# When the gate and up weights of the last feed-forward block are transposed by DMA

### What is the reference?

```python
x = x + _L0_xattn_ref(_layernorm(x), ctx_2048, ctx_2048)      # 16 heads, causal
x = x + _L0_ffn_ref(_layernorm(x), gate_w, w1, w2, w3)        # 8 experts, top 2
x = x + _L1_xattn_ref(_layernorm(x), ctx_2048, Wq, bq, Wkv, bkv, Wp, bp)  # q, k, v and probabilities quantized
x = x + _L1_ffn_ref(_layernorm(x), w_gate, w_up, w_down, ln_weight)       # the tail

def bit_linear(x, w):            # in the tail: activations to 8 bits, weights to -1, 0, 1
    qx = activation_quant(x)     # per row
    qw = weight_quant(w)         # per matrix
    return einsum('bsh,oh->bso', qx, qw)
h = silu(bit_linear(x, w_gate)) * bit_linear(x, w_up)   # w_gate, w_up: 2048 x 512
return bit_linear(rms_norm(h, ln_weight), w_down)
```

### What does the change do?

The two DMA transposes of `tern_d[0]` (gate) and `tern_d[1]` (up) leave their place ahead of the second attention's tiles. The first is issued as soon as PE has transposed the last expert slot's hidden rows (`h_turned`), the second behind the combination (`moe_added`) and the first two loads of keys, ahead of the transposes of the queries. The instructions themselves, their sizes and their queue are the same.

```diff
             sp.dma_start(wq_sb, Wq.rearrange("(k p) n -> p k n", p=P)).then_inc(wq_loaded, 16)
             sp.dma_start(bq_row, bq.partition_broadcast(P)).then_inc(wq_loaded, 16)
 
+            def turn_weights(w):
+                sp.dma_start_transpose(wT[w].rearrange("p o c n -> p (o c) n"), tern_d[w]).then_inc(wT_in, 16)
+
+            sp.wait_ge(h_turned, 2 * SLOTS)
+            turn_weights(0)
+
...
             sp.wait_ge(moe_added, 3 * NT)
             load_keys(0)
             load_keys(1)
+            turn_weights(1)
             q_rows = qst_d.rearrange("h r n -> (h r) n").rearrange("(m p) n -> p m n", p=P)
...
             load_queries(1)
-            for w in range(2):
-                sp.dma_start_transpose(wT[w].rearrange("p o c n -> p (o c) n"), tern_d[w]).then_inc(wT_in, 16)
             sp.dma_start(wp_sb, Wp.rearrange("(k p) n -> p k n", p=P)).then_inc(wp_loaded, 16)
```

### What did one profiled run look like?

How to read it: one execution, slowest core, us unless ns; L and a number is a source line. 1 busy time by engine, 2 the same in 40 slices (tenths; PEclk the granted TensorE clock), 3 DMA queues, 4 the chain that set the end, 5 groups by cost and what they waited for, 6 DMA issues and landing times.

```text
span 1580.7 us, 24025 instructions
## 1 busy us (share of the span) xinstructions
PE 1310.6 (83%) x8549; PEld 768.5 (49%) x8596; DVE 1212.1 (77%) x1799; ACT 997.3 (63%) x1291; POOL 335.0 (21%) x317
## 2 busy tenths in 40 slices
PE   8992888888865799999999997655777777779886
PEld 3441455555534566666666664313343444444333
DVE  6998899999976655555666664876999999984963
ACT  5775788888853455544455551335889888882574
POOL 1113200000004444445552004001112111110440
PEclk9996999999987899999999999766888778779998
DMA  8996455445344899999999975399887789783001
GB/s 293 288 288 164 94 114 133 121 117 122 79 167 190 327 416 417 414 417 418 415 415 403 354 273 173 65 204 212 174 170 171 162 164 177 164 145 96 1 1 53
DMA packets 453868, 338.65 MB, mean 214 GB/s; under 512 B 367464, under 2 KB 369512, under 8 KB 453136
## 3 DMA queue, kind: packets, MB, share of 16 engines
q1 hardware_dynamic: 439488, 291.31, 63.6%
q0 software_dynamic: 9920, 37.75, 6.3%
q10 hardware_dynamic: 4368, 8.39, 1.4%
HBM read 205.86 MB, written 38.01 MB: 154 GB/s over the span
## 4 chain that ended last, share of the span: by engine, by line
PE 37%; DVE 29%; issue 16%; DMA 7%; ACT 5%; POOL 3%; SPq 2%; POOLq 0%; DVEq 0%; ACTq 0%
DVE arena L2066 12%; PE scores L1137 8%; DMA arena<-in_L_ffn_w 5%; PE bank L1169 4%; PE scores L1236 4%; PE bank L1019 4%; PE scores L1003 2%; DVE arena L1836 2%; PE bank L1283 2%; DVE arena L1822 2%; PE scores L1002 2%; ACT arena L1480 2%; PE scores L1265 1%; PE bank L1381 1%; POOL xs_d L861 1%
## 5 line engine op out<-in xcount | busy, mean ns | idle before, releaser
L2066 DVE TENSOR_SCALAR_CACHE_REDUCE arena<-scores,arena 128x1024 f32<-128x1024 f32 x256 | 314.4, 1279 | 45.2 <-PE scores L1236 44.3
L1920 DVE TENSOR_TENSOR wlo<-raw,whi 128x2048 fp32r<-128x2048 f32 x92 | 219.8, 2409 | 157.8 <-ACT whi L1531 157.8
L1610 ACT ACTIVATE arena<-arena 128x2048 int16<-128x2048 f32 x128 | 273.5, 2149 | 74.9 <-POOL arena L902 39.3
L1236 PE MATMUL scores<-arena 96*128 96x512 bf16 x512 | 193.3, 485 | 85.3 <-DVE arena L2066 77.9
L1531 ACT ACTIVATE whi<-raw 128x2048 fp32r<-128x2048 f32 x92 | 173.2, 1908 | 51.1 <-PE scores L1137 51.1
L1169 PE MATMUL bank<-arena 128*128 128x512 f32 x368 | 163.8, 594 | 4.0 <-DMA arena<-in_L_ffn_w 3.9
L1137 PE MATMUL scores<-whi,xhi 128*128 128x512 f32 x368 | 159.3, 433 | 3.8 <-DVE xlo L1924 2.1
L1137 PE MATMUL scores<-whi,xlo 128*128 128x512 f32 x368 | 146.3, 398 | 0.0
L1137 PE MATMUL scores<-wlo,xhi 128*128 128x512 f32 x368 | 146.2, 397 | 0.0
L1480 ACT ACTIVATE arena<-scores 128x512 f32<-128x512 f32 (+3 forms) x256 | 116.6, 506 | 26.2 <-PE scores L1003 26.2
L1822 DVE TENSOR_REDUCE arena<-scores 128x1 f32<-128x640 f32 (+3 forms) x128 | 127.6, 1018 | 4.8 <-PE scores L980 4.4
(11 more groups left out here) (292 smaller groups left out, 2336.3 us busy)
## 6 DMA issues: line engine op xcount, KB each, us to landing
raw<-in_L_ffn_w SPq DMA_DIRECT2D x92, 1024.0 KB, 13.2
arena<-in_L_ffn_w SPq DMA_DIRECT2D x46, 1024.0 KB, 18.4
arena<-arena SPq DMA_DIRECT2D x32, 256.0 KB, 2.9
kst_d<-arena POOLq DMA_DIRECT2D x16, 384.0 KB, 5.6
tern_d<-arena POOLq DMA_DIRECT2D x12, 512.0 KB, 6.8
arena<-kst_d SPq DMA_DIRECT2D x16, 384.0 KB, 4.0
xs_d<-arena SPq DMA_DIRECT2D x23, 256.0 KB, 2.9
arena<-xs_d SPq DMA_DIRECT2D x22, 256.0 KB, 16.4
```

The lines of the kernel that those rows point to most:

```text
L1236: ins = pe.matmul(scores[:, s:s + 512], qhead[h % 2][0:K3, t * P:(t + 1) * P], khead[h % 2][0:K3, s:s + 512], start=True, stop=True)
L1610: act.activation(dst, src, ACT.Exp, bias=ebias[n % SBUFS], scale=-1.0, accum_out=rsum[h % 2][:, t:t + 1]).then_inc(p_ready, 1)
L1920: dve.tensor_tensor(wlo[:, n % SPLITS], raw[:, n % RAWS], whi[:, n % SPLITS].bitcast(F32), ALU.subtract).then_inc(lo_done, 1)
L2066: dve.tensor_scalar(ssb[i][:, s:s + 1024], scores[:, s:s + 1024], nsq[:, h, t:t + 1], None, ALU.mult, ALU.min, accum_out=nmx[i][:, half:ha ...
```

### How fast was the old version?

| what | value |
|---|---|
| median of 3 runs | 1581.54 us (1578.25 to 1591.35) |
| the profiled execution's own time | 1582.63 us |
| its span in the profile | 1580.7 us |
| PE busy | 1310.6 us (83%) |
| DVE busy | 1212.1 us (77%) |
| ACT busy | 997.3 us (63%) |
| POOL busy | 335.0 us (21%) |
| the chain that ended last | PE 37%, DVE 29%, issue 16%, DMA 7%, ACT 5% |
| second attention, DVE L2066 | 256 instructions, 314.4 us, mean 1279 ns |
| second attention, PE scores L1236 | 512 instructions, 193.3 us, mean 485 ns |

### Did it help?

The edit hardly moved the run time (-0.48%).

The changed kernel takes 1574.83 us (median of 20 runs, 1568.6 to 1582.76) against 1582.1 us before (20 runs). The ratio is 0.9952, with a 95% interval of 0.9939 to 0.9965: about 7.5 us faster. The forecast was 1566.5 us, about 15 us faster. The profiled execution's span is 1574.0 us, against 1580.7.

What follows compares the result with a forecast made beforehand. The prediction took SyncE's queue to bound the start of the second attention, and DVE the steady part behind it. Its terms were 1581.5 - 16.4 + 0.5 + 1 = 1566.6 us; it predicted 1566.5 us, range 1559 to 1577.

Steps and rivals of the forecast that it cites:

- the removed hold is worth 16.4 us: Start of the second attention: two weight transposes hold SyncE's queue, stalling all engines; removing them gains 16.4 us whole.
- the up transpose is nearly free behind the key loads (0.5 us): SyncE's queue before the query transposes: the up transpose needs about 8.2 us, fits almost exactly, and adds 0.5 us.
- the gate transpose beside the gathers costs 1 us: Gathers of the experts' rows, from about 964 us: late gathers and sums bunching up on DVE add 1 us.
- strongest way to the other side: Gate transpose starves the gathers and up transpose the query tiles, by 10 us each; time ends at about 1585 us.

### Why the gain was half of what was predicted

**The main cause.** With the two weight transposes taken out from ahead of the first transpose of probabilities, the change gained about 17 us at the start of the second attention. It gave more than half of that back in the combination of the experts' rows, because the DMA transpose of the gate weights ran beside the indirect gathers of the experts' rows. The gathers' median time from issue to landing rose from 3.6 to 10.7 us, that of the last one from 3.5 to 14.1, and the combination, which needs the last one, ended later: from the first gather's issue to the last one's landing it was 33.4 us instead of 24.0. The long hold of SyncE's queue by this transpose, 26.8 us, is not what cost the time: the key loads behind it were issued 16.8 us after the last gather's landing, as before. With one wait added, so that this transpose starts only when the gathers have landed, the kernel took 1565.34 us (ratio 0.9901, interval 0.9883 to 0.9918) against 1574.83 us (ratio 0.9952) for the change as made. The kernel before took 1582.1 us.

**That the removed hold is worth 16.4 us: right.** The prediction took the 16.4 us for which the two transposes held SyncE's queue, ahead of the first transpose of the probabilities, for a stall of all engines that the whole kernel would gain. From the last gather's landing to the first transpose of the probabilities it took 82.3 us before and 65.5 after, and 65.3 with the gate transpose behind the gathers. With the up transpose alone moved it was 73.1. What follows that first transpose kept its length within 2 us (510.3 us before, 512.3 in the changed kernel, 510.3 with the gate transpose behind the gathers), so the gain does reach the end.

**That the up transpose is nearly free behind the key loads (0.5 us): right as far as the runs can tell.** It holds the queue for 10.0 us rather than 8.2, and the first query transpose comes 1.7 us later after the gathers than before (27.7 against 26.0 us, with the gate transpose out of the way). The queue then has slack: at the last query transpose the distance is 54.6 us against 55.4 before. With this transpose alone moved the kernel took 1573.46 us, ratio 0.9949 (0.9933 to 0.9966): 5 to 11 us gained for 8.2 us of queue taken out.

**That the gate transpose beside the gathers costs 1 us: wrong; this is the term that failed.** The prediction added two busy times, about 12 us for the gathers and 10 us for the transpose, and found that 22 us just fit before the last landing. The sum had two faults. The 12 us were read from a stretch that ends before the last gathers; over all of them, from 962 to 1000 us, the gathers' queue has 38.8% of 38 us, or 14.7 us. With 9.2 us for the transpose the sum would still be 24 us. Far more important, the times don't add: in the changed kernel the two took 16.6 us (43.7%) and 18.1 us (47.5%), 34.7 us in all. The transpose needed twice the 9.2 us that it took when it ran behind the gathers. The DMA engines read 1.12 busy from 970 to 980 us and moved 149 GB/s, where the kernel before moved 188 at a share of 0.67. The cost on the path was 9.4 us in the profile, and 8 to 9.5 us by the ratios and medians. The prediction had named this, as its strongest way to the other side, with nearly the right size (the gathers starved by 10 us), together with the query tiles starved by as much, which did not happen.

**Bytes, or the form of the transfer.** A plain load of the same 2 MB, issued at the same moment in place of the transpose, left the last gather at 3.5 us and the kernel at 1564.5 us (ratio 0.9886). It too slowed some gathers, to 8.8 us at most, but it had landed 9.9 us after its issue, before the last gather was issued. So it is not the bytes as such. The transpose moved its 2.10 MB in about 8,200 packets, 255 bytes each; the plain load used 144 packets in the same stretch. Whether the small packets or the transposing itself slows the gathers was not separated.

**Two engines issue, one set of DMA engines moves.** The Trainium skill, "DMA: Bandwidth & Descriptors", section "Issuing engines are not separate DMA queues", says that DMAs issued by the scalar, sync and gpsimd engines all run on the same 16 DMA engines and interleave. The trace agrees: SyncE's transpose and GpSimd's gathers stretch each other (18.1 us instead of 9.2, and 16.6 instead of 14.7). The Trainium skill, "Advanced Engine Details and Errata", section "X-Bar Transpose (TRN2)", says that transposing DMAs are as fast as regular ones. Here they are not: 9.2 us of the engines as a transpose alone, 5.1 us as a plain load beside the gathers. The measurement decides.

**What stays open.** With the gate transpose alone moved the kernel took 1587.89 us (ratio 1.0041, interval 1.0026 to 1.0057), so there the collision costs about 15 us: the kernel lost 6.5 on the whole, although 8.8 were gained ahead of the first transpose of probabilities. Its last gather took 20.8 us. Up to that point that kernel does the same as the changed one, where the collision cost 8 to 9.5 us. No run explains the difference.

### What carries over to other kernels?

An idle queue is not an idle set of DMA engines: before a DMA transpose is moved into a gap of its issuing queue, look at what other queues move there and whether the path waits for the last of it. Don't trust a sum of the busy times of a transpose and of gathers measured apart; here the sum was 24 us and the two together took 35. A wait that starts the transpose behind the last gather, into a stage where the DMA engines were idle (share 0.00 from 990 to 1000 us in the kernel before), about doubled the gain.

### What did the runs show that was not expected?

- A 2 MB DMA transpose holds its issuing queue for 8.0 to 8.7 us behind the gathers or ahead of the probabilities, 9.7 to 10.4 us behind two key loads, and 26.8 to 27.3 us beside the gathers. The hold of the queue thus shows the contention directly. A plain 2 MB load at the same moment held it for 0.34 us and landed in 9.9.
- The DMA share doesn't tell the rate: from 980 to 1000 us the changed kernel had a share of 0.89 at 174 GB/s, while the plain load beside the same gathers ran at 326 GB/s from 970 to 980 us with the same share, 0.89.
